# Edge stage of a graph attention layer: bias products grouped per two tiles, scores held in two places

## What was changed

The bias products leave `edge_project` and get a function of their own, `edge_biases`, which writes those of two tiles (four products) in a row, between the query and the key products of each half of a step. The scores of the first two heads now lie behind the skip columns of one bank, those of the last two behind the skip columns of another. ScalarE copies them in two parts, and the copies of tiles 2 and 3 each wait for the scores that go into their bank.

```diff
--- before.py
+++ after.py
@@ -201,7 +201,7 @@
         y_ps = ps("y_ps", [P, R, 512])
         qk_ps = ps("qk_ps", [P, 2, 512])
         vs_ps = y_ps[:, :, :].rearrange("p (a b) c -> p a b c", a=2)
-        score_ps = vs_ps[:, 1, 0, HV:HV + R * H].rearrange("p (r h) -> p r h", h=H)
+        score_ps = [vs_ps[:, m, 1, HV:HV + 2 * R].rearrange("p (r h) -> p r h", h=2) for m in range(2)]
         states = nc.dram_tensor("states", [P * TP, HV + H], fp32, kind="Internal").ap()
 
         loaded = sem("weights_loaded")
@@ -793,7 +793,7 @@
 
             def edge_running_max(g, j):
 
-                dve.wait_ge(e_score_copied, g + 1)
+                dve.wait_ge(e_score_copied, 2 * g + 2)
                 dve.wait_ge(e_seq_ready, 2 * g + 2)
                 nc.vector.tensor_tensor_scan(run_max[:, :], meta_b[:, j % 2, 0:SEQ], seq[:, j % 2, :], -BIG, ALU.add, ALU.max).then_inc(e_run_ready, 1)
 
@@ -1237,17 +1237,16 @@
                 if e_past(g, -4) and r == 0:
                     act.wait_ge(e_mix, 4 * (g - 4) + 3)
                 act.wait_ge(e_vs_ps_ready, R * g + r + 1)
-                if r == R - 1:
-                    act.wait_ge(e_score_ready, 2 * g + 2)
+                if r >= 2 and not e_fix(g, 0):
+                    act.wait_ge(e_score_ready, 2 * g + r - 1)
                 nc.scalar.copy(vs[:, j % 4, r, :, :], vs_ps[:, r % 2, :, 0:HV]).then_inc(e_vs_copied, 1)
 
-            def edge_scores(g, j):
+            def edge_scores(g, j, m):
 
                 if e_past(g, -2):
                     act.wait_ge(e_expo_ready, g - 1)
-                act.wait_ge(e_score_ready, 2 * g + 2)
-                nc.scalar.copy(seq[:, j % 2, :].rearrange("p (h t) -> p h t", t=R + 1)[:, :, 1:R + 1],
-                               score_ps.rearrange("p r h -> p h r")).then_inc(e_score_copied, 1)
+                nc.scalar.copy(seq[:, j % 2, :].rearrange("p (h t) -> p h t", t=R + 1)[:, 2 * m:2 * m + 2, 1:R + 1],
+                               score_ps[m].rearrange("p r h -> p h r")).then_inc(e_score_copied, 1)
 
             def edge_weights(g, j):
 
@@ -1310,12 +1309,13 @@
                     edge_negative(i - 3, j - 3)
                 if edges:
                     edge_copy(i, j, 2)
+                    edge_scores(i, j, 0)
                 if e_live(i, -1):
                     act.wait_ge(e_logit_ready, i)
                     nc.scalar.activation(eexp[:, (j - 1) % 2, :], logit[:, :], ACT.Exp, scale=-1.0).then_inc(e_eexp_ready, 1)
                 if edges:
                     edge_copy(i, j, 3)
-                    edge_scores(i, j)
+                    edge_scores(i, j, 1)
 
             act.preload_act_table_set("natural_log_exp_and_others")
             x_norm(0, 0)
@@ -1383,6 +1383,18 @@
                         last = nc.tensor.transpose(hT_ps[:, c, r * P:(r + 1) * P], xn[:, side, (C * r + c) * P:(C * r + c + 1) * P], ident[:, :])
                     last.then_inc(e_hTps_ready, 1)
 
+            def edge_biases(g, j, m):
+
+                if not e_past(g, -1) and m == 0:
+                    pe.wait_ge(yscaled, 2 * BLOCKS)
+                if e_past(g, -1) or m == 1:
+                    pe.wait_ge(e_vs_copied, R * g + 2 * m)
+                if e_past(g, -1) and m == 0:
+                    pe.wait_ge(e_score_copied, 2 * g)
+                for r in range(2 * m, min(2 * m + 2, e_rows(g))):
+                    for side, at in ((0, WB['v']), (1, WB['s'])):
+                        nc.tensor.matmul(vs_ps[:, r % 2, side, 0:HV], ones3[:, :], bias3[:, at:at + HV], start=True, stop=False)
+
             def edge_queries_keys(g, j, m):
 
                 n = 2 * g + m
@@ -1391,6 +1403,8 @@
                         pe.wait_ge(e_hT_ready, 4 * g + 2 * side + 2)
                     if e_past(g, -1) or m >= 1:
                         pe.wait_ge((e_prod_ready, e_kT_ready)[side], n)
+                    if side == 1:
+                        edge_biases(g, j, m)
                     for c in range(C):
                         last = nc.tensor.matmul(qk_ps[:, side, :], weights[:, c, m * P:(m + 1) * P], hTe[:, j % 2, 2 * side + c, :],
                                                 start=(c == 0), stop=(c == C - 1))
@@ -1398,15 +1412,6 @@
 
             def edge_project(g, j, r):
 
-                t = R * g + r
-                if not e_past(g, -1) and r < 2:
-                    pe.wait_ge(yscaled, 2 * (BLOCKS - 1) + r + 1)
-                if e_past(g, -1) or r >= 2:
-                    pe.wait_ge(e_vs_copied, t - 1)
-                if r == 1 and e_past(g, -1):
-                    pe.wait_ge(e_score_copied, g)
-                for side, at in ((0, WB['v']), (1, WB['s'])):
-                    nc.tensor.matmul(vs_ps[:, r % 2, side, 0:HV], ones3[:, :], bias3[:, at:at + HV], start=True, stop=False)
                 for c in range(C):
                     nc.tensor.matmul(vs_ps[:, r % 2, 0, 0:HV], hTe[:, j % 2, c, r * P:(r + 1) * P],
                                      wv_sb[:, c, :, :].rearrange("p h v -> p (h v)"), start=False, stop=(c == C - 1))
@@ -1418,16 +1423,16 @@
             def edge_scores(g, j, m):
 
                 pe.wait_ge(e_prod_ready, 2 * g + m + 1)
-                if m == 0:
-                    pe.wait_ge(e_vs_copied, R * g + 2)
                 for r in range(R):
-                    last = nc.tensor.matmul(score_ps[:, r, 2 * m:2 * m + 2], prodT[:, m, r * P:(r + 1) * P], head_sel[:, :], start=True, stop=True)
+                    last = nc.tensor.matmul(score_ps[m][:, r, :], prodT[:, m, r * P:(r + 1) * P], head_sel[:, :], start=True, stop=True)
                 last.then_inc(e_score_ready, 1)
 
             def e_step(i, j):
                 edges = not e_fix(i, 0)
                 if edges:
                     edge_queries_keys(i, j, 0)
+                else:
+                    edge_biases(i, j, 0)
                 edge_project(i, j, 0)
                 if e_live(i, 1) and not e_fix(i, 1):
                     edge_transposes(i + 1, j + 1, 0)
```

## The program it belongs to

```python
def _L0_gnn_ref(feat, src, dst, Wq, bq, Wk, bk, Wv, bv, Wskip, bskip, Wg, bg, ln_scale, ln_bias, prelu_alpha):
    ...
    q = (feat @ Wq + bq).reshape(n, H, D)
    k = (feat @ Wk + bk).reshape(n, H, D)
    v = (feat @ Wv + bv).reshape(n, H, D)
    score = jnp.einsum('ehd,ehd->eh', q[src], k[dst]) / np.sqrt(D).astype(np.float32)
    m = jax.ops.segment_max(score, dst, num_segments=n)
    a = jnp.exp(score - m[dst])
    denom = jax.ops.segment_sum(a, dst, num_segments=n)
    sa = a / denom[dst]
    agg = jax.ops.segment_sum(v[src] * sa[..., None], dst, num_segments=n)
    rst = agg.reshape(n, HD)
    skip = feat @ Wskip + bskip
    gate = jax.nn.sigmoid(jnp.concatenate([skip, rst, skip - rst], axis=-1) @ Wg + bg)
    rst = gate * skip + (1.0 - gate) * rst
    ...
    return jnp.where(rst > 0, rst, prelu_alpha * rst)
```

## Where the time went without the edit

| | before |
|---|---|
| time, median of 3 (lowest to highest) | 2212.41 us (2212.38 to 2212.65) |
| profiled execution: its own time, its span | 2210.24 us, 2208.2 us |
| whole span: busy share of TensorE, VectorE, ScalarE, GpSimd | 92%, 94%, 81%, 58% |
| 1600 to 1800 us (edge stage): busy us of 200 of TensorE, VectorE, ScalarE, GpSimd | 200.00, 189.07, 138.79, 153.28 |
| 1600 to 1800 us: granted TensorE clock | 1.00 |

### Profiler output for the unedited kernel

The page is one execution under the profiler, slowest core; times in us unless marked ns, Lnnn a source line. Parts: engine busy times, 40 slices in busy tenths (PEclk is TensorE's granted clock), DMA queues, the critical chain, the costliest instruction groups (busy, mean ns, idle before and its releaser), DMA issues. The chain is left out here.

```text
span 2208.2 us, 40941 instructions
## 1 busy us (share of the span) xinstructions
PE 2036.0 (92%) x9823; PEld 1436.4 (65%) x9823; DVE 2071.5 (94%) x6456; ACT 1795.8 (81%) x4772; POOL 1276.9 (58%) x1354
## 2 busy tenths in 40 slices
PE   2999999999999999999998999999999999999991
PEld 1666666666666666666675666666666666666661
DVE  6899999999999999999998599999999999999987
ACT  2999999999999999999997576766666766666762
POOL 1344444444444444444666667777777777777834
PEclk9999999999999999999999999999999999999995
DMA  4499999999999999999998423333333332333311
GB/s 144 120 271 272 264 265 275 265 270 263 275 270 270 267 265 275 265 269 271 283 291 222 152 85 110 107 107 98 113 108 107 110 106 97 110 108 110 108 61 48
DMA packets 124231, 412.66 MB, mean 187 GB/s; under 512 B 22056, under 2 KB 23638, under 8 KB 124130
## 3 DMA queue, kind: packets, MB, share of 16 engines
q0 software_dynamic: 56592, 177.02, 37.6%
q1 hardware_dynamic: 67538, 234.61, 28.2%
HBM read 259.34 MB, written 155.48 MB: 188 GB/s over the span
## 5 line engine op out<-in xcount | busy, mean ns | idle before, releaser
L1352 PE MATMUL y_ps<-wd_sb,hTe 128*128 128x257 f32 x3136 | 791.4, 395 | 0.0
L1352 PEld LDWEIGHTS y_ps<-wd_sb,hTe 128*128 128x128 f32 x3136 | 567.1, 191 | 150.1 <-issue 84.0
L1138 ACT ACTIVATE xn<-xt,xbias,rsqrt 128x256 f32<-128x256 f32 x784 | 404.6, 586 | 27.3 <-DVE xbias L563 26.0
L422 POOL TENSOR_TENSOR rsqrt<-moments,guard 128x8 f32<-128x8 f32 (+1 forms) x200 | 38.8, 194 | 615.9 <-DVE moments L554 600.3
L424 POOL TENSOR_TENSOR rsqrt<-rsqrt,nhalf 128x8 f32<-128x8 f32 (+1 forms) x200 | 327.6, 1638 | 15.6
L1177 ACT ACTIVATE prodT<-y_ps 128x256 f32<-128x256 f32 x784 | 286.2, 370 | 8.0 <-PE y_ps L1352 8.0
L549 DVE BATCH_NORM_STATS2 xstats<-xt 128x6 f32<-128x256 f32 x784 | 273.9, 411 | 7.0 <-DMA xt<-in_x 7.0
L517 POOL DMA_INDIRECT out_rows<-ut,idx_b x197 | 248.3, 1260 | 53.0 <-issue 52.9
L1242 ACT COPY vs<-y_ps 128x528 f32<-128x528 f32 x197 | 117.5, 596 | 191.2 <-PE y_ps L1424 118.1
L634 DVE TENSOR_TENSOR wy<-y_ps,lns_bc 128x514 f32<-128x514 f32 x392 | 247.1, 671 | 10.6 <-ACT prodT L1177 10.6
L487 POOL DMA_INDIRECT xt<-in_x,idx_b x197 | 213.1, 1082 | 59.5 <-issue 59.3
(11 more groups left out here) (185 smaller groups left out, 3909.7 us busy)
## 6 DMA issues: line engine op xcount, KB each, us to landing
xt<-in_x SPq DMA_DIRECT2D x196, 512.0 KB, 6.5
ut<-in_x POOLq DMA_DIRECT2D x100, 512.0 KB, 7.3
out_rows<-ut SPq DMA_DIRECT2D x100, 512.0 KB, 5.6
vs<-in_x POOLq DMA_DIRECT2D x96, 512.0 KB, 6.9
out_rows<-vs SPq DMA_DIRECT2D x96, 512.0 KB, 4.9
states<-acc SPq DMA_DIRECT2D x49, 536.0 KB, 3.4
xt<-in_x,idx_b POOLq DMA_INDIRECT x197, 2.9
out_rows<-ut,idx_b POOLq DMA_INDIRECT x197, 2.6
```

Source lines behind the costliest of these rows:

```text
L1138: last = nc.scalar.activation(xn[:, b, r * F:(r + 1) * F], xt[:, j % XS, r * F:(r + 1) * F], ACT.Identity, bias=xbias[:, b, r:r + 1], scal ...
L1352: last = nc.tensor.matmul(y_ps[:, r, 0:F + 1], hT[:, b, (C * r + c) * P:(C * r + c + 1) * P], wd_sb[:, c, :], start=False, stop=(c == C - 1))
```

## Forecast, written ahead of the run

TensorE was taken to set the edge stage's pace, 19.42 us a step. Two packs fewer save 0.54 us a step, 26 us in 49 steps, less 2 to 3 us for a new wait: 2188 us, range 2180 to 2201.

## Timing with the edit

The edit saved 0.66% of the run time.

| | before | after |
|---|---|---|
| time, median (lowest to highest) | 2212.46 us (2212.38 to 2212.65) | 2197.91 us (2197.05 to 2199.05) |
| ratio, 95% interval | | 0.9934 (0.9917 to 0.9952) |
| profiled execution: its own time, its span | 2210.24 us, 2208.2 us | 2199.05 us, 2197.4 us |
| one step of the edge stage, steps 1 to 24 | 19.43 us | 18.95 us |
| one step of the edge stage, the 22 steps after that | 19.43 us | 19.39 us |

The kernel became 14.5 us faster, 0.66%. The step lengths are distances between starts of the same ScalarE copy (`acc<-seg_max`) in the trace, 24 steps from the first of them and then 22 more. The gain of 0.48 us a step is complete in the first half of the edge stage and almost absent in the second.

What follows compares the result with a forecast made beforehand.

Steps and rivals of the forecast that it cites:

- The size of a pack: TensorE, edge stage: a pack's fixed cost, 0.10 us going in, 0.10 coming out, 0.11 inside; two fewer save at most 0.62.
- its middle between 0.40 and 0.62: Saving per edge-stage step from two packs fewer: 0.54 us, between 0.40 (inner part stays) and 0.62; 26 us in 49 steps.
- The new wait for the copy of tile 1: Second pack waits for ScalarE's copy of tile 1, ending about when query products reach it; 2 to 3 us taken off.
- The step that failed: Limits on the new 18.9 us step: VectorE at 18.4 us of work, ScalarE with 2.3 us idle time; GpSimd unnamed.
- The case for slower: Later keys push the copy of tile 1 back 0.7 us a step; net 0.1 us over 49 steps, 2217 us; chance 0.04.

## Afterwards

### Why the prediction had the direction right and the gain too large

The kernel was forecast at 2188 us, in a range of 2180 to 2201, and measured 2197.91 us. The forecast gain was 24 us, the measured one 14.5 us. That the time still fell into the range is owed to the range's width: what took the missing 9 us is not among the things that the prediction weighed.

**The main cause of the gain.** Each pack of three-row bias products among full-height products costs a fixed time on TensorE: going in, coming out, and once inside, 0.10 us each. The change halves the packs from four to two a step, and an undisturbed step went from 19.43 to 18.95 us. With each pack of four cut into two again, and everything else of the change kept, a step took 19.49 us and the kernel 2214.56 us, beside 2212.63 for the kernel before. The Trainium skill, TensorEngine Tiling (Array Packing), section Key Properties, says that changing the tiling mode drains TensorE. The trace agrees that the two kinds of products meet at a price, 0.06 to 0.10 us at an edge with wide products or transposes. The bias products are also bf16 where their neighbours are f32, and no run here separates the type from the height or shows that a drain is the mechanism.

**The size of a pack, nearly right.** The prediction read 0.31 us for a pack: 0.10 going in, 0.10 coming out, 0.11 inside. It took 0.54 us off a step as its middle between 0.40 and 0.62, of which the halfway point is 0.51; 0.48 was measured. The two lengths of a pack now on record, 0.549 us for four products and 0.324 for two, put the inner part at 0.10. So each of the three packs that stood behind key products or transposes cost 0.30. The fourth stood behind the scores. In the kernel before (timeline of TensorE, start us, busy us):

```profile
1707.01 0.95 PE L1424 MATMUL y_ps<-head_sel,prodT 128*128 128x2 f32 x8
1707.89 0.39 PE L1409 MATMUL y_ps<-bias,ones 3*128 3x264 bf16 x2
1708.21 1.16 PE L1411 MATMUL y_ps<-wv_sb,hTe 128*128 128x264 f32 x4
1709.20 1.03 PE L1414 MATMUL y_ps<-wskip_sb,hTe 128*128 128x257 f32 x4
1710.07 0.95 PE L1424 MATMUL y_ps<-head_sel,prodT 128*128 128x2 f32 x8
1710.88 1.96 PE L1395 MATMUL qk_ps<-hTe,wq_sb 128*128 128x512 f32 x4
```

The scores last 0.88 us ahead of the pack and 0.81 ahead of query products: 0.07 going in. The value products behind the pack last 0.99, but in the kernel after they last 0.97 to 0.98 directly behind scores with no pack between: only 0.02 coming out. That pack cost 0.07 + 0.10 + 0.02 = 0.19. So three at 0.30 and one at 0.19 became two at 0.30: 1.09 - 0.60 = 0.49 us, beside the 0.48 measured. The prediction applied one price to all places.

**The new wait for the copy of tile 1.** The second pack must wait until ScalarE has copied tile 1. The prediction saw that this had next to no room and took 2 to 3 us off for it. In the first 24 steps it cost nothing: TensorE is busy 349.97 of 350 us from 1250 to 1600 us. Later it did stop TensorE, by 0.34 to 0.60 us in most steps and 1.17 in one, but it was not the cause: when GpSimd was made lighter, with that chain untouched, TensorE's idle time between 1700 and 2080 us went from 8.4 to 0.1 us.

**The step that failed.** When the prediction asked what could hold the shorter step, it weighed VectorE and ScalarE and left GpSimd out, which put its cost at nothing. GpSimd issues 12 indirect DMAs a step, and its busy share of 77% before hid that it was nearly full: the gaps between its DMAs, put down to "issue", are 0.30 us each and stay at 0.30 even in the steps in which VectorE waits for GpSimd. In the kernel before GpSimd still waited for VectorE's result rows, 0.4 to 0.6 us in most steps; in the kernel after it did not wait for them once between 1290 and 2080 us. The new step had taken that room away, and with it the means to catch up.

How far ahead GpSimd is can be read from the time between the end of the last source gather's instruction and VectorE's first use of its rows. In the kernel before it is 5.8 us, falls to 4.4 when a long and a short step come one after the other (20.6 and 18.2 us from one ScalarE copy to the next, a pair that returns every eight steps), and is back at 5.8 one step later. In the kernel after it is 5.5 us up to 1492 us, falls to 2.7 behind the first such pair (19.80 and 18.16 us) and stays there, and falls to 1.8 behind the second, at 1702 us in the 25th step. There VectorE begins to wait, about 1.2 us in nearly every step, and the delay goes on through ScalarE to TensorE: the steps took 19.39 us instead of 18.95. With one scatter of four left out in each step, the kernel after took 2186.68 us and kept 18.94 us a step to the end; the same omission in the kernel before gave 2210.51, the same within the measurement as 2212.46 (ratio 0.9993, interval 0.9983 to 1.0002). With the lighter GpSimd on both sides the change is worth 2210.51 - 2186.68 = 23.8 us, and with the full one 14.5, so the late GpSimd cost about 9 us; 22 steps at 0.45 us make 10. That 23.8 equals the forecast gain is in part luck: a pack was priced a little too high, the wait for the copy of tile 1 was given 2 to 3 us and cost nothing, and the two nearly cancel.

**Slower was rightly held unlikely.** The case for slower was that keys, computed 0.5 us later behind the pack, would push ScalarE's copy back by 0.7 us each step. ScalarE does wait longer for the keys, up to 1.7 us where it was 0.9, but in the first half nothing of it reached TensorE.

### What to carry to other kernels

Products of a few rows between full-height ones cost a fixed time for each pack, besides 0.11 us for each product here, and a pack costs less where its neighbour already pays an edge: read both from start to start of the neighbours, at every place. When the pacing engine gets faster, look for the next limit among all engines, and count an engine that issues DMAs by the length of its chain a step, gaps included, not by its busy share: here that share was 80% both where the engine kept pace and where it did not. An engine that no longer waits for anything has lost what it needs to catch up after a long step, and may hold the pace only until one comes. A wait that shows on the pacing engine names the last link; follow it back before blaming it.

### What the runs showed of the hardware

GpSimd's indirect DMA instructions are longer where they begin inside a long VectorE instruction. A scatter and a gather of the kernel after, in the second half and in the first, each with the VectorE instruction in which it began (GpSimd row, then VectorE row):

```profile
1804.35 2.31 POOL L517 DMA_INDIRECT out_rows<-ut,idx_b  x1 [0.30 <-issue]
```

```profile
1804.19 1.24 DVE L820 TENSOR_TENSOR wv<-vs,aw 128x1056 f32<-128x1056 f32 x1
```

```profile
1413.52 1.83 POOL L487 DMA_INDIRECT xt<-in_x,idx_b  x1 [0.30 <-issue]
```

```profile
1413.25 1.22 DVE L981 SCALAR_TENSOR_TENSOR pos<-ut,xt 128x1024 f32<-128x1024 f32 x1
```

Such DMAs take 0.97 (scatters) and 1.01 us (gathers) at their shortest. The scatter ends 1.23 us after the VectorE instruction does, the gather 0.88 us after, about one undisturbed length each. These two are no exceptions. In the traces of all five kernels, between 1250 and 2080 us, 389 of 2426 indirect DMAs took over 1.3 us, and every one of the 389 began while a VectorE instruction of over 1 us was running; none that began elsewhere took over 1.28 us. Of the 905 that began inside such an instruction, 883 ended 0.85 to 1.27 us after its end, wherever in it they had begun. The Trainium skill, SBUF — State Buffer, section SBUF: two separate sides, describes this as an exclusive lock on a port pair that VectorE and GpSimd share, held for a whole instruction, which a VectorE instruction with two SBUF inputs also takes, against a GpSimd one that reads SBUF. All the VectorE instructions of over 1 us have at least two SBUF inputs, and the rows agree with it; no run here took the overlap away, so it is not shown as the cause.

The length of GpSimd's chain then depends on what it meets, and that changes when it falls behind. In the five steps from 1380 to 1480 us of the kernel after, one gather of a step took 1.82 to 1.91 us and nothing else over 1.3. In the five from 1800 to 1900 us a scatter took 2.31 to 2.33 and a gather 1.61 to 1.73 in each step (in one step a second gather took 1.88). That this change of meetings is what kept GpSimd from catching up is suggested by these rows and not shown. What makes the long and the short step every eight steps is open too; they come in all five kernels, and with the lighter GpSimd the kernel after is back at its old distance one or two steps later.
